# A two-layer decoder on one core: packed rows of the last attention by unit, and other slots and loads in the front

**Trace summary.** One profiled execution on the slowest core, in us unless ns is written; L12 is line 12 of the kernel. 1 busy time (PEld: TensorE's weight loads), 2 busy tenths in 40 slices (PEclk: granted clock), 3 DMA queues, 4 the chain that ended last, 5 costly groups with the idle time before them and its releaser, 6 DMA issues.

```text
span 833.3 us, 16149 instructions
## 1 busy us (share of the span) xinstructions
PE 724.8 (87%) x5744; PEld 539.4 (65%) x5744; DVE 492.8 (59%) x1309; ACT 412.6 (50%) x1047; POOL 290.4 (35%) x398
## 2 busy tenths in 40 slices
PE   4568879899898998999999989898988677999987
PEld 2345556676665765899898967676764244767666
DVE  3567886877967885444534365444546456384642
ACT  2214447666566577554544577565634424254311
POOL 0014454555555666110000064333415435154200
PEclk8669999999999999999999999999996777699988
DMA  7354263533627362000000000000106101000000
GB/s 232 105 128 94 63 152 82 132 73 84 147 49 192 85 197 81 1 1 1 1 1 1 1 4 2 2 24 16 33 8 203 29 11 36 4 2 8 8 7 7
DMA packets 25174, 48.10 MB, mean 58 GB/s; under 512 B 7264, under 2 KB 14192, under 8 KB 25096
## 3 DMA queue, kind: packets, MB, share of 16 engines
q1 hardware_dynamic: 24376, 45.66, 21.3%
q10 hardware_dynamic: 720, 1.41, 0.5%
HBM read 17.49 MB, written 0.52 MB: 22 GB/s over the span
## 4 chain that ended last, share of the span: by engine, by line
PE 59%; DVE 15%; issue 10%; ACT 7%; SPq 4%; POOL 3%; DMA 2%; ACTq 0%; POOLq 0%; DVEq 0%
PE G L516 8%; PE SC L767 7%; PE SC L754 7%; PE SC L697 5%; PE G L558 4%; PE SO L740 3%; SPq L1737 3%; DVE shift_cols L1464 3%; PE SC L789 3%; PE G L866 3%; ACT causal_probs L1079 2%; PE SO L821 2%; PE SC L673 2%; PE G L521 2%; PE G L580 2%
## 5 line engine op out<-in xcount | busy, mean ns | idle before, releaser
L1094 ACT ACTIVATE exps<-SC 128x512 f32<-128x512 f32 x192 | 114.1, 596 | 122.4 <-PE SC L697 121.8
L1464 DVE TENSOR_REDUCE shift_cols<-SC 128x2 f32<-128x512 f32 x192 | 129.7, 684 | 56.8 <-PE SC L673 55.9
L1543 POOL TENSOR_TENSOR rstd<-variance,consts 128x2 f32<-128x2 f32 (+1 forms) x48 | 37.1, 774 | 294.7 <-DVE variance L1158 291.7
L1612 POOL TENSOR_TENSOR VB<-exps 128x256 f32<-128x256 f32 x128 | 95.5, 752 | 63.9 <-ACT exps L1094 63.3
L1068 ACT ACTIVATE hidden<-SC,cols 128x256 f32<-128x256 f32 x128 | 53.5, 470 | 65.5 <-PE SC L754 65.4
L1634 POOL TENSOR_TENSOR causal_probs<-causal_probs,inverse 128x256 f32<-128x256 f32 x64 | 51.6, 827 | 68.9 <-DVE inverse L1477 68.9
L673 PE MATMUL SC<-stacked_k,stacked_q 96*128 96x256 f32 x256 | 56.0, 304 | 18.0 <-DVE shift_cols L1464 13.7
L1498 DVE SCALAR_TENSOR_TENSOR R<-SC,small,R 128x128 f32<-128x128 f32 x128 | 39.0, 346 | 54.2 <-PE SC L767 53.6
L1079 ACT ACTIVATE causal_probs<-SC,negmax 128x128 f32<-128x128 f32 (+1 forms) x128 | 52.2, 423 | 37.3 <-DVE negmax L1472 37.1
L767 PEld LDWEIGHTS SC<-ffn_w,hidden 128*128 128x128 f32 x512 | 66.0, 192 | 5.3 <-issue 1.8
L697 PE MATMUL SC<-stacked_q,stacked_k 100*128 100x256 f32 x256 | 65.4, 338 | 2.9 <-ACT exps L1094 1.6
(11 more groups left out here) (244 smaller groups left out, 1503.5 us busy)
## 6 DMA issues: line engine op xcount, KB each, us to landing
stacked_k<-k_hi SPq DMA_DIRECT2D x64, 128.0 KB, 2.3
stacked_q<-q_hi SPq DMA_DIRECT2D x64, 128.0 KB, 2.4
ffn_w<-in_ffn_w SPq DMA_DIRECT2D x16, 512.0 KB, 4.5
stacked_k<-k_lo SPq DMA_DIRECT2D x32, 128.0 KB, 2.4
stacked_q<-q_lo SPq DMA_DIRECT2D x32, 128.0 KB, 2.4
packed_k<-U SPq DMA_DIRECT2D x48, 32.0 KB, 1.9
packed_q<-YN SPq DMA_DIRECT2D x48, 32.0 KB, 1.9
a_weights<-in_a_li SPq DMA_DIRECT2D x3, 256.0 KB, 7.1
```

The lines of the kernel that those rows point to most:

```text
L1094: fn(exps[:, n % EXPS, :, :].rearrange("p t q -> p (t q)"), SC[1][:, n % 2, :, :].rearrange("p t q -> p (t q)"), ACT.Exp, scale=ATTENTIONS ...
L1464: v.tensor_reduce(shift_cols[:, n // UNIT % 4, :, n % UNIT], SC[0][:, n % 2, :, :], axis=AX.X, op=ALU.max, negate=True).then_inc(head_max, 1)
L1612: v.tensor_tensor(kept[n % EXPS].rearrange("p t q -> p (t q)"), exps[:, n % EXPS, 0, :], exps[:, n % EXPS, 1, :], ALU.add).then_inc(kept_r ...
```

**Starting point.**

| what | before |
|---|---|
| median of three runs | 838.98 us (837.71 to 841.1) |
| the profiled execution, its time | 835.12 us |
| the profiled execution, its span | 833.3 us |
| mean granted TensorE clock | 0.917 of full speed |
| TensorE matmul busy | 724.8 us (87%) |
| VectorE busy | 492.8 us (59%) |
| ScalarE busy | 412.6 us (50%) |
| GpSimd busy | 290.4 us (35%) |

**Computes.**

```python
x = _layernorm(x + _L0_attn_ref(x, L0_attn_W_qkv, L0_attn_W_out))      # linear(b)
x = _layernorm(x + _L0_xattn_ref(x, ctx_512, ...))                     # heads of A1, then of A2
x = _layernorm(x + _L0_ffn_ref(x, ...))
x = _layernorm(x + _L1_attn_ref(x, ...))
x = _layernorm(x + _L1_xattn_ref(x, ctx_512, ctx_512, ...))            # heads of LX
x = _layernorm(x + _L1_ffn_ref(x, ...))

def _L1_xattn_ref(q, k, v, Wq, bq, Wk, bk, Wv, bv, Wo, bo):
    qh = (q @ Wq + bq).reshape(B, LQ, HEADS, D_K).transpose(0, 2, 1, 3)
    kh = (k @ Wk + bk).reshape(B, LKV, HEADS, D_K).transpose(0, 2, 1, 3)
    vh = (v @ Wv + bv).reshape(B, LKV, HEADS, D_K).transpose(0, 2, 1, 3)
    attn = jax.nn.softmax(jnp.einsum('bhqd,bhkd->bhqk', qh, kh) * D_K ** -0.5, axis=-1)
    out = jnp.einsum('bhqk,bhkd->bhqd', attn, vh)
    return out.transpose(0, 2, 1, 3).reshape(B, LQ, D_MODEL) @ Wo + bo
```

**Patch.** In LX, `cross_in` of batches 2 and 3 stands 14 slots earlier, each unit has a semaphore of its own, SyncE sends a unit's rows every four slots after the heads of the unit before it in the same tile have been scored, and TensorE waits by unit. In the front, W_out has its own semaphore, the rows' table is loaded ahead of the columns', the masks are made in slot 13 in place of 4, linear attentions 2 and 3 start two slots later, batch 2 enters one slot later, the values of the first batch are drawn three slots later, and four groups of weights that were loaded in `after(0)` are loaded right behind two others.

```diff
--- before.py
+++ after.py
@@ -75,7 +75,8 @@
 
 
 WEIGHTS = {
-    "l0": {"qkv": (C, 3 * C), "wout": (C, C)},
+    "l0": {"qkv": (C, 3 * C)},
+    "l0o": {"wout": (C, C)},
     "a1": {"a1_wq": (C, 512), "a1_wk": (C, 512), "a1_wv": (C, 512), "a1_li1": (P, 512), "a1_li2": (C, 512), "a1_li3": (P, 512)},
     "ctx": {"ctx_wk": (2 * CC, 512), "ctx_wv": (2 * CC, 512)},
     "a2": {"a2_wq": (C, 512), "a2_li1": (P, 512), "a2_li2": (C, 512), "a2_li3": (P, 512)},
@@ -123,7 +124,7 @@
 
 
 def linear_at(b):
-    return (FIRST, FIRST + 5, 6, 21)[b]
+    return (FIRST, FIRST + 5, 8, 23)[b]
 
 
 def context_step(b):
@@ -131,13 +132,17 @@
 
 
 def enter_at(b):
-    return HEADS * b - 10 if b else FIRST + 8
+    return (FIRST + 8, HEADS - 10, 2 * HEADS - 9, 3 * HEADS - 10)[b]
 
 
 def project_at(s):
     return HEADS * s - 8 if s else FIRST + 9
 
 
+def values_step(s):
+    return 17 if s == 0 else 14
+
+
 def after_at(s):
     return HEADS * s + OUT_AFTER
 
@@ -159,7 +164,7 @@
 
 
 def cross_in_at(b):
-    return L1_AT + PAIRS * b + 18 if b < 2 else LX_AT + HEADS * (b - 2) + 26
+    return L1_AT + PAIRS * b + 18 if b < 2 else LX_AT + HEADS * (b - 2) + 12
 
 
 def cross_values_at(b):
@@ -391,7 +396,7 @@
         logits_shifted, logits_exp, chosen_ready, dispatch_ready, final_ready = (
             per_batch_sem(n) for n in ("logits_shifted", "logits_exp", "chosen_ready", "dispatch_ready", "final_ready"))
         hi_ready, compact_hi, compact_lo = (sem(n) for n in ("hi_ready", "compact_hi", "compact_lo"))
-        packed_in, key_ones_in, packed_cleared = per_batch_sem("packed_in"), sem("key_ones_in"), sem("packed_cleared")
+        packed_in, key_ones_in, packed_cleared = [sem(f"packed_in{u}") for u in range(4)], sem("key_ones_in"), sem("packed_cleared")
         stacked = [sem(f"stacked{k}") for k in range(UNIT_SLOTS)]
         choice_in = sem("choice_in")
         shifts_in = [sem(f"shifts_in{k}") for k in range(4)]
@@ -495,6 +500,7 @@
                     wait_emptied(pe, ("num", b))
                     transposed(("oT", b), Z[b])
                     yield 5
+                    wait_weights(pe, "l0o")
                     wait_emptied(pe, ("oT", b))
                     g = fill(pe, "g", ("wout", b))
                     for t in range(TT):
@@ -537,10 +543,9 @@
                     drawn(("q", s, 0), W[at["wq"]], XN[b], slice(0, C), 0)
                     yield 3
                     drawn(("q", s, 1), W[at["wq"]], XN[b], slice(0, C), 1)
-                    yield 14
-                    drawn_values(("v", s, 0), kv, W[at["wv"]], kr, 0)
-                    yield 15
-                    drawn_values(("v", s, 1), kv, W[at["wv"]], kr, 1)
+                    for t in range(TT):
+                        yield values_step(s) + t
+                        drawn_values(("v", s, t), kv, W[at["wv"]], kr, t)
 
                 def project_out(s, t):
                     at = ATTENTIONS[s // NB]
@@ -663,8 +668,8 @@
                             pe.wait_ge(stacked[U_ % UNIT_SLOTS], 96 * (U_ // UNIT_SLOTS + 1))
                         q, kk = SQ[U_ % UNIT_SLOTS][0:3 * HD, k, :], SK[U_ % UNIT_SLOTS][0:3 * HD, k, :]
                     else:
-                        if n % HEADS == 0:
-                            pe.wait_ge(packed_in[s % NB], 16 * 24)
+                        if k == 0:
+                            pe.wait_ge(packed_in[U_ % 4], 16 * 6 * (s % NB + 1))
                         if n == STACK_HEADS:
                             pe.wait_ge(key_ones_in, 16 * 2)
                         r, c = slice(HD * k, HD * k + HD - 1), U_ % 4
@@ -943,10 +948,10 @@
 
                 act.dma_start(W["qkv"][:, :], A["qkv"]).then_inc(weights_in["l0"], 16)
                 act.dma_start(consts[:, :], A["consts"]).then_inc(consts_in, 16)
-                act.dma_start(W["wout"][:, :], A["wout"]).then_inc(weights_in["l0"], 16)
+                act.dma_start(W["wout"][:, :], A["wout"]).then_inc(weights_in["l0o"], 16)
                 nc.scalar.preload_act_table_set(EXP_AND_LN)
+                act.dma_start(rows[:, :], A["rows"].partition_broadcast(P)).then_inc(tables_in, 16)
                 act.dma_start(cols[:, :], A["cols"]).then_inc(tables_in, 16)
-                act.dma_start(rows[:, :], A["rows"].partition_broadcast(P)).then_inc(tables_in, 16)
 
                 def linear(b):
                     for t in range(TT):
@@ -1032,7 +1037,8 @@
                 def cross_in(b):
                     g = wait_filled(act, ("kq", LX * NB + b))
                     if b >= 1:
-                        act.wait_ge(packed_in[b - 1], 16 * 24)
+                        for u in range(4):
+                            act.wait_ge(packed_in[u], 16 * 6 * b)
                     for n, side in enumerate(("k", "q")):
                         fn(compact[side + "_hi"][:, :].bitcast(f32r), g[:, n * T:(n + 1) * T], ACT.Identity,
                            bias=col("b" + side)).then_inc(compact_hi, 1)
@@ -1278,7 +1284,7 @@
                                 halves[side + "_hi"][:, two_of, :].rearrange("p a b -> p (a b)"),
                                 op0=ALU.mult, op1=ALU.subtract).then_inc(*emptied((side, s, m)))
                     for t in range(TT):
-                        yield 14 + t
+                        yield values_step(s) + t
                         g = wait_filled(dve, ("v", s, t))
                         v.tensor_copy(values(s, t, 0, 512), g[:, :]).then_inc(*emptied(("v", s, t)))
 
@@ -1381,7 +1387,8 @@
                     g = wait_filled(dve, ("kq", LX * NB + b))
                     dve.wait_ge(compact_hi, 2 * b + 2)
                     if b >= 1:
-                        dve.wait_ge(packed_in[b - 1], 16 * 24)
+                        for u in range(4):
+                            dve.wait_ge(packed_in[u], 16 * 6 * b)
                     for n, side in enumerate(("k", "q")):
                         last = v.scalar_tensor_tensor(compact[side + "_lo"][:, :].bitcast(f32r), g[:, n * T:(n + 1) * T],
                                                       col("b" + side), compact[side + "_hi"][:, :],
@@ -1500,7 +1507,7 @@
                     last.then_inc(*emptied(("down", i)))
 
                 def front(slot):
-                    if slot == 4:
+                    if slot == 13:
                         make_masks()
                     if head_of(slot) is not None:
                         head_maximum(head_of(slot))
@@ -1673,7 +1680,7 @@
                 sp.wait_ge(choice_made, 1)
                 for k in range(UNIT_SLOTS):
                     sp.dma_start(SK[k][3 * HD:3 * HD + UNIT, :, :].bitcast(fp32), choice.bitcast(fp32)).then_inc(choice_in, 16)
-                for group in ("ctx", "a2"):
+                for group in ("ctx", "a2", "m0", "lx", "m1", "l1"):
                     load_group(group)
 
                 def stack(s, side, U_):
@@ -1700,9 +1707,6 @@
                         stack(s, "q", U_ + j)
 
                 def after(s):
-                    if s == 0:
-                        for group in ("m0", "lx", "m1", "l1"):
-                            load_group(group)
                     if s == NB - 1:
                         yield 15
                         wait_filled(sp, ("li3", s, 1))
@@ -1727,16 +1731,15 @@
 
                 def cross_in(b):
                     s = LX * NB + b
-                    yield 1
-                    wait_emptied(sp, ("kq", s))
-                    if b >= 2:
-                        sp.wait_ge(head_scores, STACK_HEADS + HEADS * (b - 1))
                     for u in range(4):
+                        yield 1 + u if b < 2 else 2 + 4 * u
+                        wait_emptied(sp, ("kq", s))
+                        if b >= 2:
+                            sp.wait_ge(head_scores, STACK_HEADS + HEADS * (b - 2) + UNIT * (u + 1))
                         for packed, parts in ((LK[b % 2], ("k_lo", "k_hi", "k_hi")), (LQ[b % 2], ("q_hi", "q_hi", "q_lo"))):
                             for j, part in enumerate(parts):
                                 sp.dma_start(packed[j:P:4, u, :].bitcast(fp32), compact[part][HD * u:HD * u + HD, :])\
-                                    .then_inc(packed_in[b], 16)
-                        yield 2 + u
+                                    .then_inc(packed_in[u], 16)
 
                 def mix(b):
                     yield 31
```

**Estimate beforehand.** The prediction took the last attention to be bound by the hand-over of packed rows, not arithmetic. Its terms, 18 + 4 - 3 + 3 = 22 us off 838.98, gave 817 us, range 807 to 827.

**After the run.** New time over old: 0.9704, so faster.

Timed beside each other, the kernel after took 813.77 us in the median of 10 runs (806.73 to 820.92) and the kernel before 842.11 us (829.71 to 846.93). The ratio is 0.9704 with a 95% interval of 0.9644 to 0.9764: 3.0% faster. (The ratio leaves disturbed runs out, so it is not quite the quotient of these medians.) The forecast was 817 us, 22 us less; 28 us less were measured between these medians, about 25 us less by the ratio, and the profiled spans fell by 24.4 us.

The account below looks back on a forecast made before the run.

Parts of the forecast that it names:

- 18 us from the two waits: Last attention, batches 2 and 3: TensorE's waits for packed_q, 12.1 and about 6 us, both vanish; 18 us off the path.
- 4 us from the clock: Last attention: clock granted at 0.57 and 0.65 in the stretches with waits, 0.83 between; steadier work returns about 4 us.
- 3 us given back as waits for VectorE's maxima: Last attention: VectorE busy 18.79 of 20 us between the waits, so some removed idle time returns; 3 us lost.
- 3 us in the front: First matmul no longer waits 6.0 us for w_wout, but its own weights must still land; 3 us gained.
- The sum: Whole kernel: 18 + 4 - 3 + 3 = 22 us off 838.98.
- slots that were counted as zero: Masks, values and linear attentions only shift by slots; joined loads compete with the first stacked rows: zero net.
- The way to end slower: Early loads delay first stacked rows, early batch-3 rows hold up shift rows, attention slots stretch: about 845 us; chance slower 0.03.

**Why the prediction was right, and what was mis-sized.**

**The main cause.** Before, TensorE stopped ahead of the first heads of batches 2 and 3 of the last attention for 18.1 us, because that head waited for all 24 small transfers of its batch, which SyncE issued one after another in 15 us. After, these waits are gone, and TensorE's idle time in that stage fell by 17.96 us of the 24.4 us by which the profiled span fell. With only this part of the change the kernel took 816.97 us against 841.5 us, and the stage fell from 139.9 to 120.9 us; with only the front's part it took 840.06 us, and 16.0 us of the waits were there. The cause is narrower than "sent sooner": with TensorE waiting by unit (four heads) alone, at the old slots, the kernel took 819.29 us and the stage 121.3 us, and with the earlier slots alone 816.31 us and 120.0 us. Either is enough.

**18 us from the two waits.** The prediction expected both waits for the packed rows to vanish. This was right, in mechanism and in size.

**4 us from the clock.** The prediction expected steadier work to bring back a faster clock, worth 4 us. The runs do not show it as a gain of the change: over the whole span TensorE was busy for 724.8 us before and for 725.3 us after. In the last attention its busy time fell by 2.5 us in the kernel after, and by nothing in the kernel with the last attention's part alone, which lost 19.0 us of idle time and had a granted clock of 0.76 of full speed (0.77 before). With the front's part alone, where the stalls stayed, it was 9.8 us longer than before at a clock of 0.68, so that single traces differ by more than the term. In the tail the busy time fell by 4.3 us in the kernel after, rose by 1.6 us with the last attention's part alone, and fell by 5.9 us with the waits by unit alone and by 5.8 us with the earlier slots alone. What decides at which clock the tail runs stays open.

**3 us given back as waits for VectorE's maxima.** The prediction took 3 us off the gain, because VectorE was busy for 18.79 of 20 us between the two stalls. This did not happen. TensorE's waits for these maxima (`shift_cols`) over the whole span, before and after (microseconds in total, times, longest):

```profile
PE SC L673 <- DVE shift_cols L1464: 16.7, 14, 3.3
```

```profile
PE SC L678 <- DVE shift_cols L1471: 10.4, 14, 2.8
```

This fall belongs to the front: with the last attention's part alone these waits were 16.1 us, with the front's part alone 10.2 us. Inside the last attention they were 3.0 us before and 2.7 us after, and TensorE's idle time there beside the 18.1 us was 5.9 us before (23.97 - 18.1) and 6.0 us after. The step that failed was to read a nearly full VectorE as a limit on TensorE. Between the two stalls TensorE itself was busy for 18.95 of the 20 us. The kernel after has a stretch as full, with no stall ahead of it: TensorE was busy for 19.45 of the 20 us before (length, busy time of TensorE, of its weight loads, VectorE, ScalarE and GpSimd, granted clock as a share of full speed, DMA share, GB/s).

```profile
670.00:680.00 10.00, 8.97 (x94) 4.96 (x86) 8.88 (x22) 5.37 (x14) 5.87 (x8) 0.97 0.08 21
680.00:690.00 10.00, 9.62 (x72) 5.21 (x65) 9.75 (x25) 5.63 (x15) 7.79 (x9) 0.71 0.16 42
```

VectorE is busy for 18.63 of these 20 us, and TensorE's waits for the maxima from 665 to 695 us come to 0.4 us.

**3 us in the front.** Placed wrongly, and its size is not settled. The prediction put 3 us at the first matmul, which no longer waits for W_out, and nothing on the slots that moved. The first matmuls did start 1.9 us sooner, at 4.11 us in place of 6.03 us, because they no longer waited for W_out, but only 0.1 us of that was left at the first score product. These are pieces of the chain of waits of the kernel after (start, length, what):

```profile
0.74 3.23 DMA XN<-in_xT
...
4.11 2.91 PE G L472 x4
...
8.31 0.77 PE G L480 x2
9.08 0.73 PE G L481 x2
...
12.06 1.24 PE G L496 x6
...
17.39 2.57 PE G L472 x4
```

The same steps of the kernel before:

```profile
6.03 2.94 PE G L467 x4
...
10.26 0.46 PE G L475 x2
10.72 0.42 PE G L476 x2
...
13.00 1.24 PE G L491 x6
...
18.31 2.11 PE G L467 x4
```

The context products took longer (their first two lines 0.77 and 0.73 us in place of 0.46 and 0.42 us), so that the lead was 0.94 us at the numerators (13.00 against 12.06). The next batch's products then took 2.57 us in place of 2.11 us, and half a microsecond was left. The first stacked rows landed in 2.66 us in place of 2.31 us, and 0.1 us was left.

Single traces scatter here, though. The wait for W_out took 5.9 to 7.9 us in the four traces with the old front, the wait for the tokens 4.1 and 3.8 us in the two with the new one. In the four kernels with the old front the first score product came at 43.6, 44.9, 44.9 and 46.9 us, in the two with the new one at 43.5 and 44.0 us: in the mean 45.1 against 43.8 us, 1.3 us sooner. From there to the last stacked score product the old front took 269.1, 267.8, 270.6 and 270.8 us and the new one 267.2 and 268.3 us, in the mean 269.6 against 267.8 us, 1.8 us less, where the prediction had said zero. Together that is about 3 us, the size that the sum had, but the front's part alone measured 1.4 us less between the medians, with no certain difference.

TensorE's idle time parts the two fronts more clearly. Up to the last stacked score product it was 52.7 to 55.7 us in the four traces with the old front and 47.9 and 48.0 us in the two with the new one. The largest part of this is the waits for VectorE's maxima in the stacked attentions: 13.7 or 13.8 us in each of the four, 7.7 and 7.8 us in the two, while the waits for its results in `Z` there rose from 7.9 to 9.0 us. Between the kernels before and after, longer busy time took most of it back (257.1 against 262.8 us for the same products). Two of the four traces with the old front also have 262.8 us, so the longer busy time is not shown to come from the change. Which of the moved slots shortens the waits was not tried.

**The sum.** That 22 us came near the measured 25 us is partly luck. The 18 us stand on a mechanism that the runs confirm; the 4 us of clock did not show over the span, the 3 us given back did not come, and the front's gain came in part from slots that were counted as zero.

**The way to end slower.** The prediction's way to about 845 us was that joined loads delay the first stacked rows and early rows hold up the shift rows. The wait for the first stacked rows was 4.4 us after and 4.9 us with the front's part alone (4.0 us before), so the loads cost little. A hold-up of shift rows showed once, 1.9 us, in the kernel that waits by unit but sends at the old slots; in the kernels that spread the sends TensorE's list of waits shows none.

The Trainium skill ("DMA: Bandwidth & Descriptors", Rules for kernel authors) advises to issue a transfer early, compute, and wait on its semaphore late. This case agrees: sending sooner alone removed the waits. What it had to get ahead of was less the landing, 1.90 us, than the row of issues before it, 15 us.

**What to carry to other kernels.**

Many small transfers behind one semaphore make their first user pay for the issue of the last: count issues times issue time (here 24 times 0.64 us) before blaming latency. Let the user wait for the part it needs, or start far enough ahead; when one is done, the other brought nothing here. A lead won at the start of a chain must be followed along the chain before it is entered into a sum: of 1.9 us at the first matmul 0.1 us reached the first score product of the same trace.

**What the runs showed of the hardware that was not expected.**

The clock did not follow TensorE's idle time alone. With the long stall gone, the kernel after still ran part of the last attention at the lower level. These are windows of it, in microseconds (length, busy time of TensorE, of its weight loads, VectorE, ScalarE and GpSimd, granted clock, DMA share, GB/s):

```profile
650.00:660.00 10.00, 10.00 (x60) 4.30 (x54) 4.30 (x9) 4.80 (x14) 4.46 (x6) 0.50 0.16 46
660.00:670.00 10.00, 9.45 (x54) 6.36 (x58) 6.32 (x15) 4.18 (x11) 5.78 (x8) 0.50 0.08 22
670.00:680.00 10.00, 8.97 (x94) 4.96 (x86) 8.88 (x22) 5.37 (x14) 5.87 (x8) 0.97 0.08 21
```

TensorE was busy for 19.45 of 20 us at a granted clock of 0.50 (1.2 GHz), and then at 0.97 (close to 2.4 GHz) in the next ten. The Trainium skill ("TensorE: Matmul & The Clock Gate", Part 1, What's actually happening) says that the throttled clock is the default and that activity releases it. These rows show that a high busy share in the profile did not go with the full clock here; what in the work made it rise is not shown.

The column of the granted clock is no guide at the very start of the span. Up to the first score product it reads 0.99 in the kernel after and 0.73 in the one before, yet the first context products took 0.77 us in the former and 0.46 us in the latter, and the 67 products of that stretch kept TensorE busy for 23.76 us against 21.25 us.
